# Merging a matmul group's two steps and moving one tile's post-processing forward in a chunked recurrence with two layer norms and an int8-style matmul

## The diff under test

It records the 24 matmuls of an mm2 group as one step, where there were two (16 that read xh, then 8 that read xl); the order of the matmuls is the same. And it moves two calls of the second row tile, p1b and the x load, from behind mm1's third group to a place ahead of ln3a of the second tile and of that group.

```diff
         def mm2_group(c, i, n):
...
+            combos = [(xh, wch, xhk, "wch"), (xh, wcl, xhk, "wcl"),
+                      (xl, wch, xlk, "wch")]
             nmm = 3 * NDT
+            items = []
             idx = 0
-            for combos in ([(xh, wch, xhk, "wch"), (xh, wcl, xhk, "wcl")],
-                           [(xl, wch, xlk, "wch")]):
-                items = []
-                for (ht, wt, hk_, wk_) in combos:
-                    for k in range(NDT):
-                        items.append((... e.matmul(...),
-                            [hk_, wk_], [f"psm2{bk}"]))
-                        idx += 1
-                P.step_multi("tensor", items)
+            for (ht, wt, hk_, wk_) in combos:
+                for k in range(NDT):
+                    items.append((... e.matmul(...),
+                        [hk_, wk_], [f"psm2{bk}"]))
+                    idx += 1
+            P.step_multi("tensor", items)
...
             mm1_pair(1)
             if 1 <= k <= NCH:
                 p2_i(k - 1, 0)
+                p1b_i(k - 1, 1)
+            if 1 <= k and 2 <= k + 1 < NCH:
+                x_load(k + 1, 1)
             if 2 <= k:
                 ln3a_i(k - 2, 1)
             mm1_pair(2)
-            if 1 <= k <= NCH:
-                p1b_i(k - 1, 1)
-            if 1 <= k and 2 <= k + 1 < NCH:
-                x_load(k + 1, 1)
             if 2 <= k:
                 ln3b_i(k - 2, 0)
                 ln3b_i(k - 2, 1)
```

More of the change, by code:

```diff
@@ L384, in mm2_group @@
             bk = (i * 2 + n) % 2
-            xhk, xlk = f"xh{p}", f"xl{p}"
+            xhk, xlk, Ak, Bk = f"xh{p}", f"xl{p}", f"A{p}", f"B{p}"
+            stk = f"stats{p}"
+            sc = sc_of(p)
+            combos = [(xh, wch, xhk, "wch"), (xh, wcl, xhk, "wcl"),
+                      (xl, wch, xlk, "wch")]
             nmm = 3 * NDT
+            items = []
             idx = 0
-            for combos in ([(xh, wch, xhk, "wch"), (xh, wcl, xhk, "wcl")],
-                           [(xl, wch, xlk, "wch")]):
-                items = []
-                for (ht, wt, hk_, wk_) in combos:
-                    for k in range(NDT):
[L393 to L399, removed]
-                            [hk_, wk_], [f"psm2{bk}"]))
-                        idx += 1
-                P.step_multi("tensor", items)
+            for (ht, wt, hk_, wk_) in combos:
+                for k in range(NDT):
+                    items.append((lambda e, ii=i, nn=n, kk=k, b=bk, hh=ht,
+                                  ww=wt, pp=p, st=(idx == 0), sp=(idx == nmm - 1):
+                                  e.matmul(
+                        psm2[b][:, 0:512],
+                        hh[pp][:, kk * CT + ii * 128: kk * CT + (ii + 1) * 128],
+                        ww[:, kk * D + nn * 512: kk * D + (nn + 1) * 512],
+                        start=st, stop=sp),
+                        [hk_, wk_], [f"psm2{bk}"]))
+                    idx += 1
+            P.step_multi("tensor", items)
         def mm2_evac(c, i, n):
```

## What the kernel has to compute

```python
lam = sigmoid(log_lambda_raw)
values = (1.0 - lam) * (einsum('btd,ed->bte', x, Wb) + bb)
h_all = linear_recurrence(lam, values)          # h[t] = lam*h[t-1] + values[t]
z = einsum('btd,ed->bte', h_all, Wc) + bc + x
z = layernorm(z) * gamma + beta
x = layernorm(x + z)
# second layer: rows and columns scaled by absmax/127, rounded, multiplied, scaled back
acc = round(x / lhs_scale) @ round(rhs / rhs_scale)
y = layernorm(x + acc * lhs_scale * rhs_scale)
```

## Where the time went without the edit

| what | value |
|---|---|
| time, three runs | 2704.48, 2712.39 and 2825.71 us, median 2712.39 |
| the profiled execution's own time | 2700.26 us |
| its span, slowest core (core 5) | 2697.9 us; cores 2687.5 to 2697.9 |
| granted TensorE clock of that core | 0.851 |
| busy: PE, ACT, DVE, POOL | 1837.2 (68%), 1079.2 (40%), 882.3 (33%), 603.7 us (22%) |
| chain that ended last | PE 41%, ACT 23%, issue 15%, DVE 14%, POOL 3%, DMA 2% |
| PE idle before L354 (x transposes) | 405.2 us, of it 396.0 put down to the load of x |
| x loads | 64, 512 KB each, 4.2 us from issue to landing |

### Its profile

One profiled execution on the slowest core, in us unless ns is written; L12 is line 12 of the kernel. 1 busy time (PEld: TensorE's weight loads), 2 busy tenths in 40 slices (PEclk: granted clock), 3 DMA queues, 4 the chain that ended last, 5 costly groups with the idle time before them and its releaser, 6 DMA issues.

```text
span 2697.9 us, 32367 instructions; the slowest of 8 cores (2687.5 to 2697.9 us)
## 1 busy us (share of the span) xinstructions
PE 1837.2 (68%) x11392; PEld 1152.2 (43%) x11392; DVE 882.3 (33%) x1898; ACT 1079.2 (40%) x1733; POOL 603.7 (22%) x264
## 2 busy tenths in 40 slices
PE   0348766666778666667787666667876666677842
PEld 0126444444445434444554444444554444444520
DVE  1222333333332333333333333333333333333221
ACT  2133344444343444444433344443434444434333
POOL 0001222221122222221222222212222222112220
PEclk9999888888898887888888888888988888889875
DMA  4210001101100000100000011111000110110000
GB/s 148 69 32 9 16 24 32 32 32 32 32 10 31 24 32 32 32 32 32 13 27 26 30 32 32 32 32 32 9 32 24 32 32 32 32 32 10 23 16 31
DMA packets 23888, 83.87 MB, mean 31 GB/s; under 512 B 3760, under 2 KB 3760, under 8 KB 23728
## 3 DMA queue, kind: packets, MB, share of 16 engines
q1 hardware_dynamic: 14848, 47.72, 6.5%
q0 software_dynamic: 8880, 34.08, 3.2%
HBM read 48.24 MB, written 33.56 MB: 30 GB/s over the span
## 4 chain that ended last, share of the span: by engine, by line
PE 41%; ACT 23%; issue 15%; DVE 14%; POOL 3%; DMA 2%; DVEq 1%; ACTq 1%; SPq 0%; POOLq 0%
PE psm L395 26%; PE psm L436 8%; ACT big L539 4%; DVE big L554 4%; ACT big L616 3%; DVE stats L620 3%; ACT big L629 3%; POOL Ab L453 3%; ACT big L593 3%; PE pstq L373 2%; PE pstx L354 2%; ACT stats L473 2%; DVE big L597 2%; ACT big L498 1%; ACT big L581 1%
## 5 line engine op out<-in xcount | busy, mean ns | idle before, releaser
L395 PE MATMUL psm<-wch,big 128*128 128x512 bf16 x2048 | 503.4, 390 | 19.1
L525 PE MATMUL psm<-big,wbh 128*128 128x256 bf16 x4096 | 475.0, 273 | 2.1 <-DVE big L362 2.1
L525 PEld LDWEIGHTS psm<-big,wbh 128*128 128x128 bf16 x4096 | 401.4, 98 | 56.2 <-issue 2.5
L354 PE MATMUL pstx<-idf,big 128*128 128x128 f32 x512 | 135.3, 419 | 405.2 <-DMA big<-x 396.0
L445 ACT ACTIVATE Ab<-psm,zcol,stats 128x512 f32<-128x512 f32 x128 | 99.4, 777 | 635.7 <-PE psm L436 631.2
L395 PEld LDWEIGHTS psm<-wch,big 128*128 128x128 bf16 x2048 | 196.8, 101 | 297.1 <-issue 104.0
L453 POOL TENSOR_TENSOR Ab<-Ab,csbc 128x1024 f32<-128x1024 f32 x64 | 150.3, 2349 | 627.2 <-ACT Ab L445 627.2
L354 PEld LDWEIGHTS pstx<-idf,big 128*128 128x128 f32 x512 | 94.3, 221 | 414.6 <-issue 414.5
L411 DVE SCALAR_TENSOR_TENSOR big<-psm,big 128x512 f32<-128x512 f32 x128 | 88.6, 692 | 523.9 <-PE psm L395 498.7
L373 PE MATMUL pstq<-idb,big 128*128 128x128 bf16 x512 | 73.9, 298 | 266.3 <-DVE big L632 155.0
L436 PE MATMUL psm<-qrs,big 128*128 128x512 bf16 x1024 | 246.1, 384 | 6.0 <-ACT Ab L445 5.2
(11 more groups left out here) (72 smaller groups left out, 1861.5 us busy)
## 6 DMA issues: line engine op xcount, KB each, us to landing
big<-x SPq DMA_DIRECT2D x64, 512.0 KB, 4.2
y<-big POOLq DMA_DIRECT2D x32, 1024.0 KB, 7.1
big<-wbT SPq DMA_DIRECT2D x1, 4096.0 KB, 22.2
big<-wcT SPq DMA_DIRECT2D x1, 4096.0 KB, 16.5
big<-rhs SPq DMA_DIRECT2D x1, 4096.0 KB, 15.9
gbc<-gamma SPq DMA_DIRECT2D x1, 512.0 KB, 6.3
bbc<-beta SPq DMA_DIRECT2D x1, 512.0 KB, 8.0
ccbc<-bc SPq DMA_DIRECT2D x1, 512.0 KB, 10.4
```

The source lines that it names most:

```text
L354: items.append((lambda e, j=jj, i=ii, oo=o, b=bk, pp=p: e.transpose(pstx[b][:, oo * 128:(oo + 1) * 128], x_[pp][:, i * D + j * 128: i * D ...
L395: sp=(idx == nmm - 1): e.matmul(psm2[b][:, 0:512], hh[pp][:, kk * CT + ii * 128: kk * CT + (ii + 1) * 128], ww[:, kk * D + nn * 512: kk * ...
L525: st=(idx == 0), sp=(idx == nmm - 1): e.matmul(psm1[b][:, oo * CT:(oo + 1) * CT], w[:, kk * D + jj * 128: kk * D + (jj + 1) * 128], xx[pp] ...
```

## Measured

New time over old: 1.022, so slower.

The changed kernel takes 2763.67 us, against 2708.43 us for the kernel before in the same series: a ratio of 1.022, interval 1.02 to 1.0239. The forecast was 2712 us, within 2675 to 2745.

What follows compares the result with a forecast made beforehand. TensorE paces a chunk of about 75 us during mm2 and mm3, then ScalarE and VectorE; -1.2 and +1.45 us gave +0.25 us a chunk, 8 us over 31, against about 2706 us: 2712 us predicted, range 2675 to 2745.

Steps and rivals of the forecast that it cites:

- The gain of the merge: Inside each mm2 group on TensorE: one boundary fewer saves 0.31 us, four times a chunk, -1.2 us.
- waiting for xl costs nothing: At the first mm2 matmul: xl, now needed before it, is ready in time; cost nothing or a few tenths.
- The queue on VectorE: At ln3a of the second tile: statistics queue behind p1b's two VectorE operations; ScalarE's wait grows from 0.62 to about 2.1 us.
- the size of the move: Between mm1 and mm2: moved p1b makes v_evac, ln3b, second-tile p2 and the split about 1.45 us later a chunk.
- The x load: Ahead of the transposes: starts some 3.5 us sooner, TensorE's 396 us wait for it shrinks; given no gain.
- The strongest counter-case: Earlier load frees the transposes, reordering costs ScalarE nothing: 2.2 us times 31 saved, 2638 us; faster by over 2%: 0.06.

## Looking back

### Why the prediction was wrong

The main cause of the loss: moving p1b of the second row tile (one operation on ScalarE, then two on VectorE) ahead of ln3a (the other layer norm's statistics, which go back and forth between these engines) lengthened the path through ScalarE and VectorE, from the first mm1 matmul to the next mm2, from 46.93 to 49.54 us a chunk, 2.61 us times 31, or 81 us. TensorE's first eight matmuls of mm2 took 0.55 us a chunk longer, or 17 us, and the merge of the mm2 steps gave back 1.24 us a chunk, or 38 us. With the move alone the kernel took 2774.2 us, with the merge alone 2658.6, with both 2763.7, and before 2703.5.

**The gain of the merge was right.** The prediction said that the boundary inside an mm2 group costs 0.31 us, four times a chunk, since the second of its two steps waits for TensorE's own last result in the same bank. The distance between the starts of the eight matmuls ahead of it and the eight behind it fell from 2.04 to 1.72 us, the stage behind its first eight matmuls from 27.1 to 25.9 us, and the kernel with the merge alone ran in 0.984 of the time.

**That waiting for xl costs nothing was right.** The merged group needs xl, the low part of h, ahead of its first matmul and not of its seventeenth. With the merge alone the path up to the first mm2 matmul is 46.98 us, for 46.93. GpSimd's subtraction, which makes xl, ends 0.4 us before the first mm2 matmul starts, before and after.

**The queue on VectorE was right, in mechanism and size.** The prediction had ScalarE's wait for ln3a's statistics grow from 0.62 to about 2.1 us, because p1b's two operations of 1.2 us stand ahead of them, and gave it 1.45 us a chunk. It grew to 2.06 us, and with the other wait taken away the path is 1.49 us longer than before (48.42 for 46.93). The Trainium skill says on "PSUM — Partial Sum Buffer", section "Engine vs sequencer instructions", that ScalarE's and VectorE's queues are strictly first in, first out; this trace agrees, for the short statistics operations do not get past the two long ones (the wait is 2.06 us), and ScalarE, held at their result, starts the next v_evac, its copy of mm1's result, only behind it.

**The step that failed is the size of the move: +1.45 us, with a second wait left out.** The prediction priced p1b's two VectorE operations and gave its ScalarE operation, which now stands right behind p2 of the first tile (the step that rounds its rows), no wait. That operation writes the second half of buffer A, and the VectorE rounding of p2 reads the first half; the kernel's bookkeeping of what a step must wait for knows one name, a key, for both. Before the change other work stood between the two and the wait was over long before. Put next to each other, ScalarE waited 1.01 us for that rounding, and p1b started 1.1 us later than it could. With the keys kept by row tile, the instructions and their order the same, the kernel took 2707.4 us, 1.0019 of before, and the path fell by 1.12 us a chunk, 35 us in all. So of the path's +2.61 us, 1.12 come from this wait and 1.49 from the queue on VectorE. It was to be read from the code: the reads and writes named by p1b and p2, beside the order of the calls, show that they meet.

**The rest, about half a microsecond a chunk, was TensorE's clock at the restart, which the prediction did not price.** Between mm1 and mm2 TensorE does only transposes, with long pauses. From the transposes of q up to mm2 the granted clock is 0.50, so the 1.2 GHz level, and mm2 starts at it. Views by stretch of the changed kernel (columns: us, busy of PE, weight loads, DVE, ACT, POOL, clock, DMA share, GB/s), from the transposes of q up to mm2, and the first eight mm2 matmuls:

```profile
1387.80:1395.90 8.10, 4.66 (x28) 3.57 (x29) 3.37 (x5) 5.09 (x8) 4.44 (x2) 0.50 0.01 2
1395.90:1398.80 2.90, 2.90 (x11) 1.14 (x9) 0.69 (x1) 1.01 (x2) 2.70 (x2) 0.58 0.00 0
```

At full clock eight such matmuls take 1.73 us. They took 2.32 us in the mean before and 2.87 in the changed kernel, 0.55 us times 31, or 17 us. With the keys apart they took 2.34, with the merge alone 2.19, with the move alone 2.02. The means hide two sorts of turn: before, turns with 1.73 us stand beside turns with about 3, and in the changed kernel no turn has less than 2.57 (core 1). What decides the moment of the rise was not tried and stays open; it is no property of either half of the change alone.

**The x load was rightly given nothing.** The wait charged to it fell from 396.0 to 304.2 us, and the kernel became slower. The transposes of q, which follow on the same queue, waited 442.9 us instead of 266.3. The load was not issued the 3.5 us sooner that the prediction gave it, either, but 2.6: in the later turns 6.24 us behind p2's last ScalarE operation on the first tile, for 8.84 before. The missed wait held it up too, for with the keys apart it was 5.12.

**The range** left no room for a second term of this size on the one side. The sum had two terms of 1.2 and 1.45 us that nearly cancel, so a term of 1.1 us that is missed, 35 us in all, and 0.5 us of clock decide the outcome. The strongest counter-case was set on the faster side; the one that came, a further wait on the ScalarE path, was not named. Two slips are too small to matter: the chunk takes 76.4 us and not 75, and 8 us on top of 2706 are 2714 and not 2712.

### What to carry to other kernels

When a call is moved, list what its first operation reads and writes and find the nearest step ahead of it, on another engine, that touches the same dependency key: if keys cover whole buffers, two operations on different halves wait for each other once they stand close, here 1.01 us. In this pipeline a step on the path should have no foreign work ahead of it in either engine's queue: two VectorE operations of 1.2 us put there cost 1.49 us a chunk. The wait for a load inside a bubble, a stretch in which TensorE mostly stands still, is worth nothing as long as the next step in that bubble waits for something later. Matmuls that add to one bank belong in one step as long as the operands of its last part are ready in time: each cut here cost a wait of 0.31 us for the engine's own result.

### What the runs showed of the hardware

TensorE's wait on its own last matmul, between two steps into one bank, cost 0.31 us with all operands ready (2.04 for 1.73 us between starts of groups of eight).

At the restart in mm2 the distances between matmuls show the two levels of the clock. Timeline of the changed kernel, weight loads, one for each matmul:

```profile
1396.79 0.15 PEld L397 LDWEIGHTS psm<-wch,big 128*128 128x128 bf16 x1 [0.28 <-issue]
1397.22 0.15 PEld L397 LDWEIGHTS psm<-wch,big 128*128 128x128 bf16 x1 [0.28 <-issue]
1397.64 0.15 PEld L397 LDWEIGHTS psm<-wch,big 128*128 128x128 bf16 x1 [0.28 <-issue]
```

They lie 0.43 and 0.42 us apart, and 1.73 / 8 = 0.216 us once the clock is up. The Trainium skill, "TensorE: Matmul & The Clock Gate", section "Wait — 56ns, not 53.3ns?", gives 426.7 and 215.7 ns for 512 columns at the two levels; this trace agrees. That 28 short transposes in the 8.1 us ahead of mm2, with PE busy for 4.66 us, leave the granted clock at 0.50 is worth knowing, and so is that kernels with nearly the same path between mm1 and mm2 (49.53 and 49.54 us with the move alone and with both) differ by 0.85 us in the first eight matmuls (2.02 and 2.87).
